# First expert gathered by pairs, lists one expert ahead, final statistics one group ahead in a Mamba and mixture-of-experts kernel

## The diff under test

Four things are changed. The eight gathers of expert 0 signal one semaphore for each pair, TensorE waits for them pair by pair, and VectorE waits for all four pairs before it goes on to the comparison for list 1. Lists are made one expert ahead (`e + 1`) in place of up to three, and VectorE's `place_in_slot` and `choose` follow two experts ahead in place of four. `scales` is split into `statistics` and `scales`; at the end the statistics of group k + 1 are issued before the scales of group k. In the first normalisation the order stays as it was.

```diff
+        pair_in = [sem(f"pair_in{j}") for j in range(CG // 2)]
...
             def hidden(e):
                 q = e % 2
                 for j in range(CG // 2):
+                    if e == 0:
+                        pe.wait_ge(pair_in[j], 32)
+                    elif j == 0:
+                        pe.wait_ge(s[f"gathered{q}"], ((e - 1) // 2 + 1) * (16 * CG))
                     if j == 0:
-                        pe.wait_ge(s[f"gathered{q}"], (e // 2 + 1) * (16 * CG))
                         pe.wait_ge(s[f"weights{q}"], (e // 2 + 1) * 32)
...
             make_list(0)
-            make_list(1)
             for e in range(NX):
                 hidden(e)
-                if e == 0:
-                    make_list(2)
-                    make_list(3)
-                elif e + 3 < NX:
-                    make_list(e + 3)
+                if e + 1 < NX:
+                    make_list(e + 1)
                 result(e)
...
-            def scales(k):
+            def statistics(k):
                 at = k % NG * GRP
                 for j in range(at, at + GRP):
                     dve.bn_stats(stats[:, j, :], xs[:, j, :]).then_inc(s["stat"], 1)
                 for j in range(GRP):
                     dve.wait_ge(s["stat"], GRP * k + j + 1)
                     dve.bn_aggr(mv_[:, at + j, :], stats[:, at + j, :]).then_inc(s["aggr"], 1)
+
+            def scales(k):
                 dve.wait_ge(s["sqrt"], k + 1)
...
             choose(0)
+            for j in range(CG // 2):
+                dve.wait_ge(pair_in[j], 32)
             place_in_slot(1)
-            for e in range(4, 7):
+            for e in range(4, NX):
                 place_in_group(e)
             choose(1)
-            place_in_slot(2)
-            place_in_group(7)
-            choose(2)
-            place_in_slot(3)
-            choose(3)
             for e in range(NX):
                 weigh(e)
-                if e + 4 < NX:
-                    place_in_slot(e + 4)
-                    choose(e + 4)
-
+                if e + 2 < NX:
+                    place_in_slot(e + 2)
+                    choose(e + 2)
+
+            dve.wait_ge(fin_in[0], 16)
+            statistics(NG)
             for k in range(NG):
-                dve.wait_ge(fin_in[k], 16)
+                if k + 1 < NG:
+                    dve.wait_ge(fin_in[k + 1], 16)
+                    statistics(NG + k + 1)
                 scales(NG + k)
...
                 for g in range(CG):
                     pool.indirect_dma_start(xe[q][:, g, :], None, table, bass.IndirectOffsetOnAxis(
-                        ap=token[:, e, g:g + 1], axis=0)).then_inc(s[f"gathered{q}"], 16)
+                        ap=token[:, e, g:g + 1], axis=0)).then_inc(s[f"gathered{q}"] if e else pair_in[g // 2], 16)
```

More of the change, by code:

```diff
@@ L1418, in scales @@
                     dve.bn_aggr(mv_[:, at + j, :], stats[:, at + j, :]).then_inc(s["aggr"], 1)
+            def scales(k):
                 dve.wait_ge(s["sqrt"], k + 1)
-                to = slice(at, at + GRP)
+                to = group(k % NG)
                 dve.reciprocal(rs[:, to], rs[:, to]).then_inc(s["recip"], 1)
@@ L1424, in scales, with add_up @@
                                          ).then_inc(s["scaled"], 1)
-            for k in range(NG):
+            def add_up(k):
                 dve.wait_ge(x_in[k], 32)
@@ L1430, in _ @@
                 dve.wait_ge(s["add"], k + 1)
+            for k in range(NG):
+                add_up(k)
+                statistics(k)
                 scales(k)
```

## The program it belongs to

```python
x = layernorm(x + mamba_layers(x))                      # (1, 4096, 256)
probs = softmax(einsum('bsd,ed->bse', x, choice_w))     # 8 experts
G, I = top_k(swapaxes(probs, -1, -2), k)                # k = 4096 * 2 // 8 = 1024 tokens an expert
x_in = take_along_axis(x[:, None], I[..., None], axis=2)
h = silu(einsum('bekd,edf->bekf', x_in, w1))            # 256 -> 512
x_mlp = einsum('bekf,efd->bekd', h, w2)                 # 512 -> 256
out = zeros_like(x).at[b_idx, I].add(G[..., None] * x_mlp)
x = layernorm(x + out)
```

## Baseline

| what | value |
| --- | --- |
| time, median of 3 runs | 2679.2 us (2676.28 to 2680.7) |
| the profiled execution's own time | 2682.56 us |
| its span in the profile | 2680.7 us |
| busy: PE, DVE, ACT, POOL | 2350.0, 1976.2, 1668.4, 1920.8 us |
| transposes of expert 0 start | 2388.01 us |
| last matmul group of expert 7 starts | 2628.26 us |
| read-back of the total issued from | 2650.24 us |

### Its profile

How to read it: one execution, slowest core, us unless ns; L and a number is a source line. 1 busy time by engine, 2 the same in 40 slices (tenths; PEclk the granted TensorE clock), 3 DMA queues, 4 the chain that set the end, 5 groups by cost and what they waited for, 6 DMA issues and landing times. The chain is left out here.

```text
span 2680.7 us, 31133 instructions
## 1 busy us (share of the span) xinstructions
PE 2350.0 (88%) x8292; PEld 1423.0 (53%) x8292; DVE 1976.2 (74%) x3026; ACT 1668.4 (62%) x3830; POOL 1920.8 (72%) x1045
## 2 busy tenths in 40 slices
PE   5999999999999999999999999999999866239994
PEld 3555555555555555555555555555555435226662
DVE  1788888888888888888888888888888863662212
ACT  5777777777777777777777777777777624012223
POOL 1788888888888888888887887888888870036762
PEclk8999999999999999999999999999999985569997
DMA  6588888888888889888888888888888885314455
GB/s 170 99 156 155 153 154 153 154 155 155 151 154 154 152 154 169 164 153 164 155 154 155 153 154 153 154 155 155 152 154 153 151 133 200 102 32 93 97 102 148
DMA packets 294696, 390.04 MB, mean 145 GB/s; under 512 B 16864, under 2 KB 206560, under 8 KB 294560
## 3 DMA queue, kind: packets, MB, share of 16 engines
q0 software_dynamic: 215760, 257.98, 62.6%
q1 hardware_dynamic: 77280, 130.65, 15.0%
q10 hardware_dynamic: 1584, 0.54, 0.1%
HBM read 124.36 MB, written 34.08 MB: 59 GB/s over the span
## 5 line engine op out<-in xcount | busy, mean ns | idle before, releaser
L1047 POOL TENSOR_TENSOR da<-da,cb 128x1024 f32<-128x1024 f32 x512 | 1371.8, 2679 | 339.5 <-DVE first L950 215.1
L945 DVE TENSOR_TENSOR_SCAN da<-da,pv 128x512 f32<-128x512 f32 x1024 | 1193.9, 1207 | 17.7
L755 PE MATMUL pv<-mv,ut 128*128 128x512 f32 x2048 | 1017.4, 619 | 107.1 <-DVE da L945 107.1
L552 ACT ACTIVATE da<-dl,rate 128x256 f32<-128x256 f32 x2048 | 845.5, 496 | 60.9 <-PE pY L780 58.4
L755 PEld LDWEIGHTS pv<-mv,ut 128*128 128x128 f32 x2048 | 374.7, 193 | 499.9 <-issue 242.6
L939 DVE TENSOR_TENSOR pv<-pv,first 128x16 f32<-128x16 f32 x512 | 90.1, 176 | 274.5 <-PE pv L755 266.1
L650 PEld LDWEIGHTS pp<-xnT,w_in 128*128 128x128 f32 x1024 | 205.6, 201 | 96.6 <-issue 68.9
L650 PE MATMUL pp<-xnT,w_in 128*128 128x256 f32 x1024 | 253.2, 392 | 4.0 <-ACT xnT L445 4.0
L676 PE MATMUL pp<-tmp,wdiag 128*128 128x256 f32 x1024 | 239.5, 381 | 0.0
L676 PEld LDWEIGHTS pp<-tmp,wdiag 128*128 128x128 f32 x1024 | 191.4, 189 | 76.9 <-issue 54.4
L1078 POOL DMA_DIRECT2D da<-da x128 | 214.5, 1676 | 24.7 <-DMA da<-da 24.2
(11 more groups left out here) (152 smaller groups left out, 2754.3 us busy)
## 6 DMA issues: line engine op xcount, KB each, us to landing
da<-da POOLq DMA_DIRECT2D x128, 1024.0 KB, 8.4
cb<-c_rows SPq DMA_DIRECT2D x128, 512.0 KB, 6.0
da<-da POOLq DMA_DIRECT2D x128, 512.0 KB, 6.0
da<-da POOLq DMA_DIRECT2D x128, 256.0 KB, 6.8
xo<-seq SPq DMA_DIRECT2D x32, 256.0 KB, 4.6
seq<-xo SPq DMA_DIRECT2D x32, 256.0 KB, 2.2
w<-in_w SPq DMA_DIRECT2D x16, 512.0 KB, 5.3
x_in<-seq SPq DMA_DIRECT2D x31, 256.0 KB, 2.7
```

The costliest lines, as they stand in the source:

```text
L552: ins_ = act.activation(da[et][:, :, n, :], dl[q][:, et, :].rearrange("p (b t) -> p b t", b=NB), ACT.Exp, scale=rate[c // NC][:, et, n:n + 1])
L755: mm = pe.matmul(pv[u % 2][:, h * HN:(h + 1) * HN, :], ut[q][b][:, et * P:(et + 1) * P], mv[q][b][:, h * HN:(h + 1) * HN, :], start=True, ...
L945: dve.tensor_tensor_scan(a[:, to], a[:, to], v[:, to], 0.0, ALU.mult, ALU.add).then_inc(s["scan_done"], 1)
L1047: pool.tensor_tensor(h, h, cb[:, b, :], ALU.mult).then_inc(s["p_done"], 1)
```

## A guess before measuring

TensorE was taken to set the expert stage's pace once expert 0's rows arrive; before that, list, gather, transposes. Gains of 19 - 1.8 - 1 - 1.5 = 14.7 us gave 2664.7 us, range 2660 to 2671.

## Measured

New time over old: 0.9942, so faster.

The changed kernel takes 2663.85 us (median of 4 runs, 2661.34 to 2665.94), the kernel before 2679.36 us (4 runs, 2676.28 to 2680.7). The ratio is 0.9942 with a 95% interval of 0.9926 to 0.9957: 15.5 us faster.

What follows compares the result with a forecast made beforehand.

Steps and rivals of the forecast that it cites:

- Expert 0's product 12 us earlier: Start of expert stage: with VectorE held back and three pairs already transposed, first hidden matmuls near 2379.5 instead of 2391.5.
- GpSimd's issues slow beside VectorE: Expert 0's gathers: first issue takes 4.41 us beside VectorE's 4.42 us comparison, against 0.96 us when VectorE is quiet.
- The wait before the fourth list and the slow start of the second product: Expert 0 on TensorE: 5.29 us wait goes, with 1 us list work and about 2 us half-speed start.
- The slower start at the low clock: Expert 0's own matmuls on TensorE start slower at the low clock: 1.5 us taken back.
- Two more lists and just-in-time gathers: Later experts: two more lists in the full-speed stretch cost 1.8 us; gathers landing just in time, 1 us allowed.
- The way to slower: Later gathers beside the results issue at 1.5 us, not 0.96; experts wait some 4.5 us; about 2696 us; chance slower 0.03.
- The tail: Last normalisation: ScalarE's 2.7 us pace stays; first scales wait behind a second group's statistics, 1.5 us lost.

## Review

### Why the prediction was right, and where its account was not

The forecast was 2664.7 us with a range of 2660 to 2671 and 14.7 us gained; measured were 2663.85 us and 15.5 us (ratio 0.9942, interval 0.9926 to 0.9957).

**Main cause.** The expert stage starts its second expert 20.1 us earlier, measured from the first gather issue (42.7 us after it, 62.8 before the change), and 16.8 us of that reach the end. The larger part comes from making the lists one expert ahead, on TensorE and VectorE. With only this and the new tail in place, expert 1 starts 13.7 us earlier and the time from the first issue to the end is 10.7 us shorter; the median was 2670.35 us, beside 2678.00 for the kernel before, so 7.7 us with an interval of 4.6 to 10.7. With everything but this in place the kernel took 2676.74 us, ratio 0.9996 with an interval of 0.9986 to 1.0006. On top of the new order, holding VectorE back starts expert 1 another 6.5 us earlier. With the old order the hold-back and the pair waits together start it 4.9 us earlier in the trace, but the ten runs could not tell that kernel from the one before.

**Expert 0's product 12 us earlier: right in size, incomplete in its cause.** The forecast put the 12 us down to VectorE being held back during the gathers, with three pairs already transposed when the last one lands, and had TensorE's first product start at 2379.5 in place of 2391.5; measured were 12.0 us. It did not name the order of the lists, and that is the step where its account failed. Undoing parts one after the other splits the 12.0 us. With the new order of the lists alone the product starts 4.0 us earlier: the 4.42 us comparison for list 2 no longer stands beside the gathers, and the transposes run a little faster (3.39 us against 3.77). The waits pair by pair bring 2.4 us on top of that (the product at 18.3 us after the first issue with them and 20.7 without, VectorE not held back), and the hold-back 5.6 us (12.7 and 18.3). These shares depend on what else is in place: with VectorE held back, the pair waits bring 2.8 us. And the forecast's two parts without the new order are worth 4.0 us of the 12.0. With the old lists TensorE has list 1 ahead of expert 0's transposes and waits for the comparison that was held back, and the product starts at 20.6 us, against 24.6 before the change.

**GpSimd's issues slow beside VectorE: right.** Without the hold-back the first issue takes 4.41 us again beside the 4.42 us comparison, the next four 1.47 to 1.56 us beside shorter products, and the rest 0.95 us. The Trainium skill, page "SBUF — State Buffer", section "Who interferes with whom", states that a VectorE instruction with two SBUF inputs contends with a GpSimd instruction that reads SBUF. The traces agree: the comparison reads two SBUF tensors and the issue its row numbers from SBUF, and it ended 0.97 us after the comparison.

**The wait before the fourth list and the slow start of the second product: right.** The forecast counted 5.29 us of idle time, 1 us of list work and 2 us of a second product that starts at half speed. From the first product of expert 0 to the transposes of expert 1 it was 38.2 us, and is 30.0. Two lines of the trace of before, a row of VectorE and a window, show where it went:

```profile
2408.28 4.42 DVE L1524 TENSOR_TENSOR hot_p<-iota,slot_p 128x4096 bf16<-128x4096 f32 x1
```
```profile
2414.00:2416.00 2.00, 2.00 (x6) 1.64 (x6) 0.71 (x4) 0.00 (x0) 0.00 (x0) 0.50 0.00 0
```

The idle 5.29 us end at 2412.79, 0.09 us after the comparison for list 3. In the program VectorE comes to it only after it has copied out list 2, which TensorE had just made, so with two lists in a row TensorE waited. The second product then ran at a granted clock of 0.50 at first and took 16.06 us, against 14.06 after the change; the list fewer is worth 1.2 us.

**The slower start at the low clock: mis-sized.** 1.5 us were taken back for it. The first product takes 15.45 us against 15.12, so 0.3 us. In all that is 12.0 + 5.3 + 1.2 + 2.0 - 0.3, which makes the 20.1 us to within rounding; the forecast had about 19. The long first product also takes back about half of the early transposes' gain: with all pairs awaited at once and VectorE held back the product starts 2.8 us later but takes 14.12 us, and 1.5 us remain at expert 1. With VectorE not held back it is 16.36 us against 13.90, and nothing remains.

**Two more lists and just-in-time gathers: right.** 1.8 and 1 us were allowed. From the start of expert 1 to the second product of expert 7 it is 200.7 us against 198.5, so 2.2 us in all: 1.8 us for the lists and 0.4 us at one expert, whose transposes waited 0.20 us for their gather and so started 31.08 us after those of the expert ahead, where it is about 30.7 us elsewhere.

**The way to slower did not come.** It had the later gathers slow down beside VectorE's work, at 1.5 us an issue. The work beside them is the weighing of the output with the gate (`weigh`), and they take 0.95 to 1.02 us there. `weigh` reads PSUM and a gate from SBUF. The Trainium skill, page "SBUF — State Buffer", section "Who interferes with whom", lets a VectorE instruction with at most one SBUF input run beside GpSimd without contention, outside the two-port modes. The trace agrees as far as these rows go. The big comparison comes after it, when the gathers are issued, and it hits the scatters, as in expert 0's:

```profile
2410.16 5.03 POOL L1605 DMA_INDIRECT x_total<-x2s,token  x1 [0.30 <-issue]
```

One scatter issue of each of the first six experts takes 4.87 to 5.03 us, against 1.55. It costs nothing, since GpSimd is idle for 2.5 us and more before the next gathers all the same.

**The tail: right in sign, mis-sized.** 1.5 us lost were forecast, 1.1 us measured; with the old tail put back alone the stretch from the first statistics to the last normalisation is 21.39 us again, against 22.48. ScalarE waits 0.44 us a group for the scales in both orders.

The sum by the traces is 20.1 - 2.2 - 1.1 = 16.8 us, and 18.1 us between the two spans, of which 1.3 us were already there at the first gather issue, ahead of all that was changed. The medians differ by 15.5 us; the interval of the ratio spans 11.5 to 19.8 us, so the two agree.

### What to carry to other kernels

Read which engine each wait really ended on before holding an engine back: a pause pays in full only if nothing that the critical engine does first depends on what is paused, and here the list order had to change with it. Where several parts of a change act on one wait, undo them one at a time; a difference of two time stamps can't be given to one of them. And where an engine's turns are set by another (ScalarE's 2.7 us here), work moved ahead of the first turn only delays it.

### What the runs showed of the hardware that was not expected

Work given early to TensorE at half clock was worth less than its length here. Twelve early transposes moved the first product 2.8 us forward, and 1.3 of them went back: the clock came up 15.8 us after the first gather issue where the transposes were spread over 8 us, and 15.9 us after it where they stood in one block just ahead of the product. With VectorE not held back the same comparison gives 23.2 us spread and 20.3 us in one block, so there the clock came up later with the early work, and all of the 2.4 us went back. These are single traces, the times of the rise are worked out from mean clocks of 2 us windows, and why the spread transposes didn't bring the clock up sooner was not tried.

Where the gathers start varies by several microseconds between traces of kernels with equal code in front of them: 2361.55, 2364.55, 2365.67, 2366.28, 2366.36, 2366.93 and 2367.18 us. This was not followed further; it is why the split above is read from that point and not from the medians.
